# Node rows for an edge MLP: gathered by indirect DMA and transposed, in place of one-hot matmuls

### Which function is being tuned?

```python
src, dst = (edge_index[0], edge_index[1])
edge_feat = jnp.concatenate([x[src], x[dst], edge_attr], axis=-1)   # 512 + 512 + 64
h = mish(edge_feat @ W1 + b1)
messages = mish(h @ W2 + b2)
agg = jax.ops.segment_sum(messages, dst, num_segments=x.shape[0])
u = mish(jnp.concatenate([x, agg], axis=-1) @ W3 + b3)
out = u @ W4 + b4
```

### What does the change do?

`xs` and `xd` are kept whole in fp32 and stored to two tables in DRAM. For every step GpSimd issues four indirect DMAs of 128 rows of 2 KB that fetch the source rows into `edge_rows`, and, once these have landed, four that fetch the target rows and add them there. `layer1` does the edge attribute matmuls (`w1c_lo` now over all 128 partitions) and then transposes each 128 x 128 block of `edge_rows` into the same PSUM bank, on top of the sum. Two steps' rows are held. The one-hots by node, the index rows' loads and the split of `xs` and `xd` go away; the one-hots of `sum_messages` stay. GpSimd's loop is unrolled, with the gathers for step s + 2 placed around the two parts of `low1(s)`.

```diff
+    xs_rows = nc.dram_tensor("xs_rows", [N, D], F32)
+    xd_rows = nc.dram_tensor("xd_rows", [N, D], F32)
...
+        idx_rows = sb("idx_rows", [P, 2, NT], U32)
...
-        w1c_lo = sb("w1c_lo", [EA, D], F32R)
+        w1c_lo = sb("w1c_lo", [P, D], F32R)
         xs_at = cursor[0]
-        xs_hi = sb("xs_hi", [P, NC, D], F32R)
-        xs_lo = sb("xs_lo", [P, NC, D], F32R)
-        xd_at = cursor[0]
-        xd_hi = sb("xd_hi", [P, NC, D], F32R)
-        xd_lo = sb("xd_lo", [P, NC, D], F32R)
-        ohT_at = cursor[0]
-        ohT = sb("ohT", [P, 2, 2, NC, SE], F32R)
-        idx_rows = sb("idx_rows", [P, 2, 2, SE], I32)
+        xs = sb("xs", [P, NC, D], F32)
+        xd = sb("xd", [P, NC, D], F32)
+        w2_raw = sb("w2_raw", [P, DC, D], F32)
+        rows_at = cursor[0]
+        edge_rows = sb("edge_rows", [P, 2, TPS, D], F32)
...
-            def load_idx_rows(s, parity):
-                for k, idx in enumerate((src, dst)):
-                    sp.dma_start(idx_rows[:, parity, k, :], rows(idx[bass.ts(s, SE)], SE)).then_inc(ld_rows[parity], 16)
-            load_idx_rows(0, 0)
-            load_idx_rows(1, 1)
             load_ea(2)
             load_ea(3)
-            with sp.Fori(1, NS // 2) as i:
-                for parity in range(2):
-                    sp.wait_ge(ohT_ready, 2 * i + parity - 1)
-                    load_idx_rows(2 * i + parity, parity)
+            for table, held, ready, stored_at in ((xs_rows, xs, xs_ready, xs_stored), (xd_rows, xd, xd_ready, xd_stored)):
+                for c in range(NC):
+                    sp.wait_ge(ready, c + 1)
+                    sp.dma_start(table[c * P:(c + 1) * P, :], held[:, c, :]).then_inc(stored_at, 16)
...
+            def low1(s, half):
+                pool.wait_ge(l1["hi"], 2 * s + half + 1)
+                pool.tensor_tensor(h_lo[:, s % 2, 2 * half:2 * half + 2, :], t1[:, half],
+                                   h_hi[:, s % 2, 2 * half:2 * half + 2, :].bitcast(F32), ALU.subtract).then_inc(l1["lo"], 1)
+            def src_gather(s):
+                if s >= 2:
+                    pool.wait_ge(l1["psum"], 2 * s - 2)
+                for t in range(TPS):
+                    pool.indirect_dma_start(edge_rows[:, s % 2, t, :], None, xs_rows[:, :],
+                                            bass.IndirectOffsetOnAxis(idx_rows[:, 0, s * TPS + t:s * TPS + t + 1], 0)).then_inc(src_rows[s % 2], 16)
+            def dst_gather(s):
+                pool.wait_ge(src_rows[s % 2], 16 * TPS * (s // 2 + 1))
+                for t in range(TPS):
+                    pool.indirect_dma_start(edge_rows[:, s % 2, t, :], None, xd_rows[:, :],
+                                            bass.IndirectOffsetOnAxis(idx_rows[:, 1, s * TPS + t:s * TPS + t + 1], 0),
+                                            compute_op=ALU.add).then_inc(both_rows[s % 2], 16)
+            pool.wait_ge(idx_rows_ready, 1)
+            pool.wait_ge(eaT_ready, 2)
+            pool.wait_ge(counted, NT // CT)
+            pool.wait_ge(xs_stored, 16 * NC)
+            src_gather(0)
+            src_gather(1)
+            pool.wait_ge(xd_stored, 16 * NC)
+            dst_gather(0)
+            dst_gather(1)
+            for s in range(NS):
+                if s + 2 < NS:
+                    src_gather(s + 2)
+                low1(s, 0)
+                if s + 2 < NS:
+                    dst_gather(s + 2)
+                low1(s, 1)
...
-                act.wait_ge(xs_sum, c + 1)
-                act.activation(xs_hi[:, c, :], x1[:, c, :], ACT.Copy).then_inc(xw_hi, 1)
-            for c in range(NC):
                 act.wait_ge(xw_ps, NC + c + 1)
-                if c == 0:
-                    act.wait_ge(w_lo_ready, 2)
-                act.activation(xd_hi[:, c, :], pg[:, c, :], ACT.Copy).then_inc(xw_hi, 1)
+                act.activation(xd[:, c, :], pg[:, c, :], ACT.Copy).then_inc(xd_ready, 1)
...
-            def layer1(s, parity, half, first=False, at_once=False):
-                if half == 0:
-                    pe.wait_ge(ohT_ready, s + 1)
+            def layer1(s, parity, half, first=False):
                 if isinstance(s, int) and s == 1:
-                    pe.wait_ge(*((xw_lo, 2 * NC), (l1["y"], 1))[half])
+                    pe.wait_ge(*((xd_ready, NC), (l1["y"], 1))[half])
                 elif isinstance(s, int) and s == 2:
                     pe.wait_ge(l1["y"], (2, 4)[half])
@@ -825,19 +838,18 @@
                     pe.wait_ge(l1["y"], 2 * s + half - 1)
                 both_parts = eaT[:, bass.ts(s, SE)]
-                high_part = eaT[0:EA, bass.ts(s, SE)]
                 for j in range(2):
                     c = 2 * half + j
                     cols = slice(c * P, (c + 1) * P)
                     dest = l1_banks(s, half)[:, j, :]
-                    for n, (part, which, k) in enumerate((part, which, k) for which, parts in enumerate(((xs_hi, xs_lo), (xd_hi, xd_lo)))
-                                                         for k in range(NC) for part in parts):
-                        if at_once and j == 0 and part in (xs_hi, xd_hi):
-                            pe.wait_ge(xw_lo, NC * which + k + 1)
-                        pe.matmul(dest, part[:, k, cols], ohT[:, parity, which, k, :], start=n == 0, stop=False)
-                    pe.matmul(dest, w1c_hi[:, cols], both_parts, start=False, stop=False)
-                    last = pe.matmul(dest, w1c_lo[:, cols], high_part, start=False, stop=True)
+                    for w in (w1c_hi, w1c_lo):
+                        pe.matmul(dest, w[:, cols], both_parts, start=w is w1c_hi, stop=False)
+                    if half == 0 and j == 0:
+                        pe.wait_ge(both_rows[parity], 8 * TPS * (s - parity) + 16 * TPS)
+                    for t in range(TPS):
+                        last = pe.matmul(dest[:, t * P:(t + 1) * P], edge_rows[:, parity, t, cols], ident[:, :], start=False,
+                                         stop=t == TPS - 1, is_transpose=True)
...
+            pe.wait_ge(xs_ready, NC)
+            layer1(0, 0, 0, True)
...
+            dve.tensor_copy(idx_rows[:, :, :], pc[:, 0, 0:2 * NT].rearrange("p (k t) -> p k t", k=2)).then_inc(idx_rows_ready, 1)
...
-            def node_onehots(s, parity, first=False):
-                dve.wait_ge(ld_rows[parity], 16 * (s - parity) + 32)
-                if not first:
-                    dve.wait_ge(l1["psum"], 2 * s - 2)
-                for which in range(2):
-                    for k in range(NC):
-                        last = dve.tensor_scalar(ohT[:, parity, which, k, :], idx_rows[:, parity, which, :], node_id[:, k:k + 1], None, ALU.is_equal)
-                last.then_inc(ohT_ready, 1)
...
-                dve.tensor_tensor(x1[:, c, :], pa[:, c, :], b1_rows[:, :], ALU.add).then_inc(xs_sum, 1)
-            for c in range(NC):
-                dve.wait_ge(xw_hi, c + 1)
-                dve.tensor_tensor(xs_lo[:, c, :], x1[:, c, :], xs_hi[:, c, :].bitcast(F32), ALU.subtract).then_inc(xw_lo, 1)
-            for c in range(NC):
-                dve.wait_ge(xw_hi, NC + c + 1)
-                dve.tensor_tensor(xd_lo[:, c, :], pg[:, c, :], xd_hi[:, c, :].bitcast(F32), ALU.subtract).then_inc(xw_lo, 1)
+                dve.tensor_tensor(xs[:, c, :], pa[:, c, :], b1_rows[:, :], ALU.add).then_inc(xs_ready, 1)
...
-                if at not in ("first", "no layer 1 after"):
-                    node_onehots(s + 2, parity)
```

More of the change, by code:

```diff
@@ L144, in gnn_ffn_stack @@
         zT_hi = nc.alloc_sbuf_tensor_at("zT_hi", [P, DC, N], F32R, offset=xin_at)
-        oh_s = nc.alloc_sbuf_tensor_at("oh_s", [P, 2, CT, N], BF16, offset=ohT_at)
-        oh_d = nc.alloc_sbuf_tensor_at("oh_d", [P, 2, CT, N], BF16, offset=ohT_at + 2 * CT * N * 2)
+        oh_s = nc.alloc_sbuf_tensor_at("oh_s", [P, 2, CT, N], BF16, offset=rows_at)
+        oh_d = nc.alloc_sbuf_tensor_at("oh_d", [P, 2, CT, N], BF16, offset=rows_at + 2 * CT * N * 2)
         ea_hl = nc.alloc_sbuf_tensor_at("ea_hl", [P, 2, AT, 2, EA], F32R, offset=ohd_at)
         ea_raw = nc.alloc_sbuf_tensor_at("ea_raw", [P, 2, 2 * AT, EA], F32, offset=xs_at)
-        w2_raw = nc.alloc_sbuf_tensor_at("w2_raw", [P, DC, D], F32, offset=xd_at)
         cursor[0] = shared
@@ L173, in gnn_ffn_stack @@
         w4_hi = sb("w4_hi", [P, DC, D], F32R)
-        assert cursor[0] <= ohT_at
+        assert cursor[0] <= rows_at
         fin_at = cursor[0]
@@ L237, in l2_banks @@
             return pg if isinstance(s, int) and (s, half) == (0, 1) else pc
-        ld_idx, ld_x, ld_ea, ld_w0, ld_b0, ld_w1, ld_b1, ld_rows, ld_w2, ld_w1c, ld_b2 = map(sem, (
-            "ld_idx", "ld_x", "ld_ea", "ld_w0", "ld_b0", "ld_w1", "ld_b1", "ld_rows0", "ld_w2", "ld_w1c", "ld_b2"))
-        ld_rows = (ld_rows, sem("ld_rows1"))
+        ld_idx, ld_x, ld_ea, ld_w0, ld_b0, ld_w1, ld_b1, ld_w2, ld_w1c, ld_b2 = map(sem, (
+            "ld_idx", "ld_x", "ld_ea", "ld_w0", "ld_b0", "ld_w1", "ld_b1", "ld_w2", "ld_w1c", "ld_b2"))
         ld_ea = (ld_ea, sem("ld_ea_odd"))
```

(30 more changed lines are left out.)

### What does the profiler show before the change?

One profiled execution on the slowest core, in us unless ns is written; L12 is line 12 of the kernel. 1 busy time (PEld: TensorE's weight loads), 2 busy tenths in 40 slices (PEclk: granted clock), 3 DMA queues, 4 the chain that ended last, 5 costly groups with the idle time before them and its releaser, 6 DMA issues.

```text
span 653.2 us, 7168 instructions
## 1 busy us (share of the span) xinstructions
PE 593.8 (91%) x2545; PEld 453.2 (69%) x2545; DVE 506.9 (78%) x714; ACT 372.3 (57%) x380; POOL 124.7 (19%) x69
## 2 busy tenths in 40 slices
PE   4783799998999999999999999999999758999995
PEld 2553576775777777767767777677688546788884
DVE  7979637596978978879789788798768576867755
ACT  1614326695676776866767767668576461425230
POOL 3325403211303303213023033031122301000001
PEclk9886699998999999999999999999999985999999
DMA  8903100001001011011010010100050392447310
GB/s 261 252 7 65 33 2 32 1 0 32 17 17 33 0 32 32 0 32 32 0 32 9 23 32 0 32 2 0 13 197 2 95 348 90 145 167 237 97 65 33
DMA packets 32654, 40.76 MB, mean 62 GB/s; under 512 B 9652, under 2 KB 18104, under 8 KB 32632
## 3 DMA queue, kind: packets, MB, share of 16 engines
q1 hardware_dynamic: 32632, 40.48, 20.6%
HBM read 39.95 MB, written 0.52 MB: 62 GB/s over the span
## 4 chain that ended last, share of the span: by engine, by line
PE 63%; DVE 25%; issue 6%; ACT 5%; DMA 0%; DVEq 0%; POOL 0%; SPq 0%; ACTq 0%
PE pc L861 13%; DVE ohT L1142 11%; PE pb L838 10%; PE pa L838 10%; PE pg L1014 7%; PE pb L990 4%; PE pa L990 3%; DVE pre L1273 3%; PE pa L840 2%; PE pb L840 2%; DVE oh_s L1092 1%; DVE oh_d L1092 1%; PE pc L714 1%; DVE t L1247 1%; ACT t L543 1%
## 5 line engine op out<-in xcount | busy, mean ns | idle before, releaser
L438 POOL TENSOR_TENSOR h_lo<-t,h_hi 128x1024 fp32r<-128x1024 f32 x32 | 79.4, 2500 | 332.7 <-ACT h_hi L574 332.7
L861 PE MATMUL pc<-w_hi,h_hi 128*128 128x512 f32 x232 | 92.0, 396 | 1.5 <-DVE pre L1273 1.5
L861 PE MATMUL pc<-w_lo,h_hi 128*128 128x512 f32 x232 | 90.3, 389 | 0.0
L861 PE MATMUL pc<-w_hi,h_lo 128*128 128x512 f32 x232 | 90.3, 389 | 0.0
L1142 DVE TENSOR_SCALAR ohT<-idx_rows,node_id 128x512 fp32r<-128x512 int32 x64 | 89.8, 1463 | 0.0
L543 ACT ACTIVATE t<-pre 128x1024 f32<-128x1024 f32 x32 | 33.9, 1060 | 78.1 <-DVE pre L1273 78.1
L1237 DVE TENSOR_SCALAR t<-t 128x1024 f32<-128x1024 f32 x64 | 45.8, 715 | 37.3 <-ACT t L543 35.3
L565 ACT ACTIVATE t<-t 128x1024 f32<-128x1024 f32 x64 | 67.5, 1055 | 6.5 <-DVE t L1241 5.5
L567 ACT ACTIVATE t<-t 128x1024 f32<-128x1024 f32 x64 | 68.0, 1062 | 2.0
L1247 DVE SCALAR_TENSOR_TENSOR t<-t,pre 128x1024 f32<-128x1024 f32 x32 | 40.2, 1256 | 23.0 <-ACT t L567 23.0
L861 PEld LDWEIGHTS pc<-w_hi,h_hi 128*128 128x128 f32 x232 | 43.5, 188 | 13.9 <-issue 5.6
(11 more groups left out here) (293 smaller groups left out, 1273.3 us busy)
## 6 DMA issues: line engine op xcount, KB each, us to landing
fw_raw<-in_L_ffn_W_dram SPq DMA_DIRECT2D x16, 1024.0 KB, 7.2
w_sb<-in_L_gnn_W_dram SPq DMA_DIRECT2D x2, 2048.0 KB, 10.4
idx_rows<-in_src_dram SPq DMA_DIRECT2D x16, 256.0 KB, 3.8
idx_rows<-in_dst_dram SPq DMA_DIRECT2D x16, 256.0 KB, 4.4
ea_raw<-in_edge_attr_dram SPq DMA_DIRECT2D x4, 512.0 KB, 8.2
fb_rows<-in_L_ffn_b_dram SPq DMA_DIRECT2D x8, 256.0 KB, 6.0
w_sb<-in_L_gnn_weight_dram SPq DMA_DIRECT2D x1, 1024.0 KB, 8.2
w_raw<-in_L_gnn_W_dram SPq DMA_DIRECT2D x1, 1024.0 KB, 8.2
```

What stands on the lines that cost most here:

```text
L438: pool.tensor_tensor(h_lo[:, parity, 2 * half:2 * half + 2, :], t1[:, half], h_hi[:, parity, 2 * half:2 * half + 2, :].bitcast(F32), ALU.s ...
L861: last = pe.matmul(dest[:, j, :], a[:, parity, k, at], b[:, k, :], start=n == 0, stop=n == 3 * DC - 1)
```

### What were the times without the change?

| | |
|---|---|
| time, median of 3 runs | 654.59 us (653.71 to 656.02) |
| profiled execution, span | 653.2 us |
| TensorE matmul (PE) busy | 593.8 us, 91% |
| VectorE (DVE) busy | 506.9 us, 78% |
| ScalarE (ACT) busy | 372.3 us, 57% |
| GpSimd (POOL) busy | 124.7 us, 19% |
| DMA | 40.76 MB, mean 62 GB/s |
| chain that ended last | PE 63%, DVE 25%, issue 6%, ACT 5% |
| one-hots in that chain (line L1142) | 11% of the span |

### What was predicted before the run?

The prediction took TensorE to bound the kernel's edge steps. From 654.6 us it took 77 for the steady steps and added 13 for the start, 591, then forecast 595 for some wait on GpSimd, range 574 to 650.

### Did it help?

New time over old: 1.0255, so slower.

The changed kernel takes 671.70 us (670.70 to 672.21, four runs) beside 655.31 us before (four runs, one more than in the table above): ratio 1.0255, interval 1.0236 to 1.0274. It is slower, by 16 us. The profiled execution has a span of 669.7 us; PE is busy for 511.7 us of it (593.8 before), DVE for 454.8 (506.9), ACT for 370.4 (372.3) and POOL for 333.6 (124.7).

The account below looks back on a forecast made before the run.

Parts of the forecast that it names:

- the steady steps: 14 steady steps were each to save 5.5 us, falling to 20.2 us a step, 77 us in all.
- the start: Before the first layer 1, two stores, then source and target gathers in turn, with TensorE idle: 13 us added.
- TensorE's part: In layer 1, fewer matmuls and 16 transposes were to cut TensorE's step by 6.7 us to about 19.0.
- the slack of the low part: On GpSimd, h's second low part, behind four gather issues of 1.2 us each, was to have 11 us of slack.
- The floor: A steady step was to take 20.2 us, with TensorE at about 19.0 and ScalarE's 17.9 close to the limit.
- such handovers: ScalarE's handovers, hidden before, were to show once its 17.9 us a step came close to the limit; 1.2 us allowed.
- The way to the other side: On GpSimd, issues or the adding DMA of 3 us or more: step 29 us, about 715 us; chance of slower 0.18.

### Why was the prediction wrong?

**The forecast was 595 us, from 77 us saved in the steady steps and 13 us spent at the start; the kernel took 671.7 us. The main cause is an order on GpSimd: the second part of the low half of h was placed behind four adding gathers, which hold GpSimd for 9.0 us a step, and TensorE's next matmuls wait for it. With that one order turned round, and nothing else, the kernel took 625.9 us, 0.957 of the kernel before; as changed it is 1.0255.** The cost of the start is the second cause: without the first two steps' gathers and transposes the changed kernel took 655.3 us, as much as the kernel before.

**TensorE's part was right.** The prediction took layer 1 from 10.7 us a step to 4.0, by eight matmuls and 16 transposes. In the trace after, TensorE's rows read:

```profile
304.43 0.48 PE L846 MATMUL pb<-eaT,w1c_hi 128*128 x1
...
305.33 0.48 PE L846 MATMUL pa<-eaT,w1c_hi 128*128 x1
```

A chunk starts every 0.90 us, 3.6 us a step. VectorE lost the 6 us of its one-hots, of which other instructions, now longer, took back 3: it is busy for 37.6 of 50 us, 19.0 us a step, after 21.6. But the step falls only to what is next in line, and there the forecast failed twice.

**The step that failed: the slack of the low part.** The prediction read that the low part of h begins 16.5 us before the matmuls that use it and takes 5, and counted 11 us of slack against four issues of 1.2 us, 4.8 together; no row stood behind the 1.2. They took 1.58, 2.25, 1.80 and 2.48 us with 0.3 us between them, 9.0 us. Even 9.0 is less than 11, and yet TensorE waits 4.9 us in every step: its own work has shrunk by some 7 us, so it comes for the low part that much sooner. The slack was a property of a step of 25.7 us. What does not shrink is the rest of the cycle. In the kernel before, `layer2` starts at 239.34 and the next low part begins 9.2 us later:

```profile
248.57 4.96 POOL L438 TENSOR_TENSOR h_lo<-t,h_hi 128x1024 fp32r<-128x1024 f32 x2 [20.81 <-ACT h_hi L574]
```

From the low part's start to that of `layer2` the changed kernel takes 287.37 - 273.37 = 14.0 us: 4.8 for the two low parts, 9.0 for the gathers, 0.2 between them. So the cycle needs 23.2 us at the least, whatever TensorE saves. The forecast step of 20.2 us left room for gathers of 6.2 us, and even at 1.2 us each they would have filled it (6.0 with 0.3 after each). The term that was mis-sized is these four issues, 9.0 us in place of 4.8. With the second gather of each step plain, its four issues took 4.8 us, the kernel 632.9 and a step 23.0.

**What made 23.2 into 25.3.** Behind the wait for the low part TensorE runs at a lower granted clock. The same 24 matmuls took 5.65 us before and 7.36 us here:

```profile
281.00:287.30 6.30, 1.43 (x11) 1.05 (x9) 6.04 (x5) 5.23 (x6) 6.00 (x3) 1.00 0.72 113
287.30:291.00 3.70, 3.63 (x9) 2.87 (x10) 3.67 (x4) 3.54 (x4) 3.22 (x3) 0.54 0.29 79
291.00:294.70 3.70, 3.70 (x18) 3.04 (x17) 2.67 (x3) 2.56 (x3) 2.90 (x2) 1.00 0.52 145
...
312.00:316.00 4.00, 3.74 (x9) 2.96 (x10) 3.96 (x4) 3.65 (x4) 3.42 (x3) 0.50 0.25 69
```

In the first window PE is busy for 1.43 of 6.3 us; in the second, right after, it is granted 0.54, that is nearly all of it at 1.2 GHz, and runs nine matmuls; in the third it has 2.4 GHz again and runs 18. The 1.7 to 2.9 us lost in this way each step stand in the cycle itself, so a wait that makes TensorE idle is paid for more than once. The Trainium skill describes a loop in which a wait in every round brings TensorE's clock down anew each time (TensorE: Matmul & The Clock Gate, "HAM oscillation — how this bites in real kernels"). The trace agrees: 0.54 and 0.50 granted behind the waits of two steps in a row (from 287.30 and from 312.00 us).

**The floor was missed, too.** With the gathers of steps 2 to 15 left out altogether the step was 22.0 us and the time 610.6 us, not 20.2 and 595. ScalarE is busy for 18 us of such a step, but it waits for VectorE and VectorE for it, twice a step each. The prediction had named such handovers and allowed 1.2 us for them, 20.2 over TensorE's 19.0; the step took 3.0 over it. That the handovers are what fills the 3.0 us is a reading of the waits, not tested by a run. So of the forecast 5.5 us a step only 3.7 were to be had, and the order of GpSimd's work took nearly all of those: 0.4 us a step was left while gathers ran.

**The start was mis-sized.** The prediction counted 13 us. Eight plain issues (83.36 to 93.3), four adding ones and the landing of the last of them, 5.6 us from its issue, stand one after the other before the first transposes at 104.88; before, layer 1 began at 87.79. The gathers for step 1's source rows were put ahead of step 0's target rows, 5 us of it. This is how far the first low part of a step lay behind, in us:

| start of the first low part | before | as changed | low parts ahead of the adding gathers |
|---|---|---|---|
| step 0 | 101.18 | 115.78 (14.6 behind) | 114.49 (13.3) |
| step 2 | 143.97 | 171.78 (27.8) | 168.22 (24.3) |
| step 4 | 197.06 | 222.86 (25.8) | 210.44 (13.4) |
| step 15 | 480.09 | 497.67 (17.6) | 452.35 (27.7 ahead) |

Up to step 0 the 13 us were about right. The term left out is the next one: step 2's rows, which the prediction gave more than a step to land, are fetched in four plain issues, a landing, four adding issues and another landing (110.91 to 130.29), and TensorE waits 9.8 us for them. With the gathers and transposes of steps 0 and 1 left out, the kernel took 16 us less and the low parts came 22 us sooner. Of the 25.8 us at step 4, 12.4 are the order again, as the last column shows.

**The way to the other side that the prediction named** was issues of 3 us or more, with GpSimd's sum of 29 us as the limit. That did not happen: GpSimd is busy for 37.3 of 50 us, and with the order turned round it does all its gathers in a step of 22.0 us. The kernel became slower with much cheaper issues, because they stood in the path of a result and not because they filled the engine.

**What stays open.** The order turned round removes something else as well. As changed, VectorE's `(t + 2) * t` runs beside GpSimd's second low part and takes 2.20 us in the mean; with both low parts ahead of the gathers it takes 1.23 us, as in the kernel before. It is not in the chain of the changed kernel's steps from 250 to 330 us, and 23.2 us and the clock already make up the 25.3, but no run separates the two. Nor did a run try ScalarE's order: there the high part of the next step stands behind the first instruction that needs `layer2`, although its input was ready 5.6 us before, and the cycle closes through it.

### What carries over to other kernels?

Before work is given to an idle engine, look for what that engine produces and who waits for it, and write the whole cycle as a sum: here 9.2 us from the consumer's start to the next product, 4.8 us of product, and the 9.0 us between its parts. Slack read from a trace belongs to that trace's step time, and shrinks by every microsecond that the change saves the consumer. Put the product first and the issues behind it, and price a chain of gathers that fills a pipeline as what it is, one after the other.

### What did the runs show of the hardware?

An indirect DMA of 128 rows of 2 KB held GpSimd for 0.95 us when it was plain and for 1.54 us when it added, with 0.3 us after each, while VectorE was quiet; beside VectorE's work the adding one took up to 2.50 us and the plain one up to 1.96. Landing, from issue, took 3.8 and 5.2 us (medians), and TensorE never waited for it in the steady steps.

VectorE suffers in turn. `(t + 2) * t` (L1238) takes 1.23 us alone and took 4.24 us from 284.16, across GpSimd's low part of 284.39 to 287.32; its mean rose from 1225 to 2202 ns, 33 us over the kernel, none of it in the chain of the steps from 250 to 330 us. With both low parts ahead of the adding gathers the mean was 1225 ns again. The Trainium skill says that a VectorE instruction with two inputs in SBUF contends with a GpSimd one that reads SBUF, over ports that one of them holds at a time (SBUF — State Buffer, "Who interferes with whom"). The row agrees: 4.24 us is about its own 1.23 and the low part's 2.93 added up. That the gathers' issues are lengthened by the same cause was not tried.
